# Two local-attention stages of an eight-stage model: instruction orders of the five engines written anew, and softmax row sums from ScalarE's accumulator

## The chip, the cores and the metric

The program runs on 8 cores of one Trainium2 chip; core c has batch element c (512 tokens of width 128) and its own copy of all weights, and the cores exchange nothing. Cores 0 to 3 are one die, 4 to 7 the other. The metric is device time in microseconds of the slowest core: median 1387.45 us of 3 runs (1378.77 to 1402.62).

Each core has TensorE (PE), VectorE (DVE), ScalarE (ACT), GpSimd (POOL) and SyncE, which issues the transfers. Each engine takes its own instructions strictly in the order of the program; semaphores tie the engines together.

## The reference

Eight blocks, each with a layer norm before and after and a residual, run one behind the other. The change lies in blocks 2 and 4, named `l0ffn` and `l1ffn`, which are whole local-attention transformers: `l0ffn` has 6 layers of 16 heads and a window of 32, `l1ffn` 2 layers of 8 heads and a window of 64. One layer (l1ffn's form, cut):

```python
h = shift_token(x)
q, k, v = jnp.split(h @ wqkv, 3, axis=-1)
q = l2norm(q) * qs
k = l2norm(k) * ksc
q, k = rotary_xpos(q, k)
sim = jnp.einsum('bhwid,bhwjd->bhwij', bq, bk)      # own window and the one before
sim = jnp.where(mask, -jnp.finfo(sim.dtype).max, sim)
attn = jax.nn.softmax(sim, axis=-1)
out = jnp.einsum('bhwij,bhwjd->bhwid', attn, bv)
x = x + o @ wo
h = shift_token(x)                                   # then layer norm * lg + lb
a, g = jnp.split(h @ w1 + b1, 2, axis=-1)
x = x + (a * jax.nn.gelu(g, approximate=False)) @ w2 + b2
```

## The kernel before, in words

Both blocks are one function, `local_layers` (L670). A layer's 512 tokens are cut into NC = 2 chunks of 256, so l0ffn is 12 half-layers and l1ffn 4; the index `i` counts them (CHUNKS = NC * DEPTH). A half-layer needs `y` of the half-layer two before it (its own tokens, L1059) and the keys, values and shifted token of the one just before.

For half-layer i the steps are, with the engine: `turn_input` (PE, L1121) transposes y; `keep_input` (ACT, L816) and `rest_of_input` (DVE, L973) split it into two parts; `project` u = 0..3 (PE, L1127; six products in l0ffn, three in l1ffn) gives queries (u even) and keys (u odd) of the two 128-token tiles in PSUM banks 0 to 3; `square` (ACT, L824), `norms` (DVE, L983), `root` (ACT, L830), `over_length` (DVE, L1011) give the lengths; `rotate` (DVE, L996 and L1002), `rotated` and `unit` (POOL, L783, L790) the turned unit vectors; `turn_unit` (PE, L1162) and `keep_turned` (ACT, L838) transpose them. Then for each group n of 8 heads (4 groups in l0ffn, 2 in l1ffn): `scores` (PE, L1177, L1183), `maximum` (DVE, L1015), `exponent` (ACT, L846, one instruction for each head), `sums` (DVE, L1020 the row sums, L1022 their reciprocal), the product with it on POOL (L799), `turn_probs` (PE, L1193), `keep_probs` (ACT, L853), `weigh_values` (PE, L1211), `keep_out` (ACT, L859). `project_values` m (PE, L1127; 8 in l0ffn, 4 in l1ffn) writes PSUM bank 7, and `keep_values` (DVE, L1027) empties it. The second part of the half-layer is `mix_heads` (PE, L1221), `add_attention` (DVE, L1031), `shift_tokens` (PE, L1230 to L1234), `moments` and `normalise` (DVE, L1037 to L1047) with `deviation` (ACT, L864) between them, `turn_normed` (PE, L1240), `keep_normed` (ACT, L870), `gate_and_up` (PE, L1247), `gelu` (ACT, L876), `hidden` (DVE, L1053), `down` (PE, L1258), `add_mlp` (DVE, L1059).

The order on each engine is written out by hand in the loops at the ends of `pool`, `act`, `dve` and `pe`: round i holds the attention of half-layer i, the second part of i - 1, and at its end the input and first projections of i + 1. ACT needs a table load where it changes between Exp, Sqrt and Gelu. At every second half-layer the weights turn: `upper_part` (ACT, L885), `split` (POOL, L774) and `tables` (POOL, L765, L767) prepare the next layer.

## Time and profile before

| | us |
|---|---|
| median of 3 runs | 1387.45 |
| the profiled execution | 1390.11 |
| its span on core 7, the slowest | 1388.3 |
| l0ffn on core 7, first transpose (139.6) to the start of the last add_mlp (814.65) | 675 |
| l1ffn on core 7, 913.5 to the start of the last add_mlp (1101.05) | 188 |

The page gives, for every engine, the time in which it was busy: PE 75%, DVE 59%, ACT 45%, POOL 40% of the span. PE's clock is written as a share of full speed: 1.00 is 2.4 GHz, 0.50 is 1.2 GHz. The view by stretches gives busy time and mean clock of a stretch; the view of waits says how long an engine stood idle before an instruction and what ended it; the timeline gives single instructions.

### The profile page before, as it was taken

The numbers are of one execution on the slowest core, as the hardware profiler recorded it, in microseconds if no ns is written. First come the engines' busy times: TensorE is split into PE (matmuls) and PEld (weight loads), VectorE is DVE, ScalarE is ACT, GpSimd is POOL, SyncE is SP. The second block draws the span as 40 slices with busy tenths as digits, with TensorE's granted clock in tenths as the row PEclk, the third lists the DMA queues.
The fourth block names the chain that finished last, engine by engine and source line by source line (L and its number), as shares of the span: only waits on it lengthen the run. The fifth ranks groups of instructions, "written<-read, shape, count | busy, mean of one in ns | idle before, by whom it ended". The sixth has DMA issues, their size and how long they took to land. (4 is left out here: it accounts for less than half of the span.)

```text
span 1388.3 us, 21680 instructions; the slowest of 8 cores (1370.3 to 1388.3 us)
## 1 busy us (share of the span) xinstructions
PE 1043.6 (75%) x8521; PEld 785.0 (57%) x8521; DVE 825.0 (59%) x1707; ACT 627.7 (45%) x1396; POOL 560.4 (40%) x414
## 2 busy tenths in 40 slices
PE   5995577878888878787878769957666786776852
PEld 4774455656666657566556555635444564564632
DVE  3663666666656566665575455345454248768967
ACT  3542446645555555654664627533544252122221
POOL 1441535635724635545555205443422124439100
PEclk9998789988777799898998989966899798888975
DMA  6001100110110100100000030010000210000000
GB/s 198 1 1 35 48 1 1 49 31 1 49 32 1 48 32 2 48 32 1 1 1 1 2 130 1 9 52 1 1 1 1 66 68 0 17 1 0 1 0 8
DMA packets 4613, 33.91 MB, mean 24 GB/s; under 512 B 416, under 2 KB 1440, under 8 KB 2080
## 3 DMA queue, kind: packets, MB, share of 16 engines
q1 hardware_dynamic: 4512, 32.51, 7.0%
q8 instruction: 69, 1.13, 0.3%
q14 instruction: 32, 0.26, 0.1%
HBM read 32.25 MB, written 0.26 MB: 23 GB/s over the span
## 5 line engine op out<-in xcount | busy, mean ns | idle before, releaser
L1127 PE MATMUL ps<-l0ffn_wqkv_upper,l0ffn_hT 128*96 128x512 f32 (+1 forms) x384 | 148.6, 472 | 87.1 <-DVE l0ffn_va L1027 42.1
L799 POOL TENSOR_TENSOR l0ffn_pr<-l0ffn_pr,l0ffn_rec 128x768 f32<-128x768 f32 x48 | 70.5, 1469 | 232.4 <-DVE l0ffn_rec L1022 232.4
L1127 PEld LDWEIGHTS ps<-l0ffn_wqkv_upper,l0ffn_hT 128*96 128x96 f32 (+1 forms) x384 | 65.6, 202 | 127.0 <-issue 76.0
L783 POOL TENSOR_TENSOR l0ffn_rq<-l0ffn_rq,l0ffn_r 128x1024 f32<-128x1024 f32 x48 | 114.4, 2384 | 50.6 <-DVE l0ffn_r L1002 50.6
L790 POOL TENSOR_TENSOR l0ffn_rq<-l0ffn_rq,l0ffn_rn 128x1024 f32<-128x1024 f32 x48 | 91.3, 1902 | 40.7 <-DVE l0ffn_rn L1011 37.8
L846 ACT ACTIVATE l0ffn_pr<-ps,l0ffn_negmax 128x96 f32<-128x96 f32 x384 | 94.6, 374 | 19.1 <-DVE l0ffn_negmax L1015 18.9
L853 ACT ACTIVATE l0ffn_pT<-ps 96x1024 f32<-96x1024 f32 x48 | 49.0, 1022 | 89.4 <-PE ps L1193 89.4
L824 ACT ACTIVATE l0ffn_squares<-ps 128x512 f32<-128x512 f32 x96 | 52.0, 594 | 82.3 <-PE ps L1127 82.3
L1027 DVE COPY l0ffn_va<-ps 96x512 f32<-96x512 f32 x96 | 65.7, 684 | 37.5 <-PE ps L1127 36.6
L983 DVE TENSOR_REDUCE l0ffn_n_or_least<-l0ffn_squares 128x16 f32<-128x1024 f32 x48 | 57.1, 1190 | 49.9 <-ACT l0ffn_squares L824 49.9
L1127 PE MATMUL ps<-l0ffn_wqkv_lower,l0ffn_hT 128*128 128x512 f32 (+1 forms) x192 | 86.5, 451 | 0.0
L1211 PE MATMUL ps<-l0ffn_pT,l0ffn_va 96*64 96x64 f32 x1536 | 64.4, 246 | 22.0 <-ACT l0ffn_norm L830 19.5
L1211 PEld LDWEIGHTS ps<-l0ffn_pT,l0ffn_va 96*64 96x64 f32 x1536 | 57.5, 158 | 39.6 <-ACT l0ffn_norm L830 24.1
L284 PE MATMUL ps<-ones,ident 128*128 128x128 f32 x288 | 44.8, 330 | 24.2 <-DVE bn_st L231 24.2
L1193 PE MATMUL ps<-ident,l0ffn_pr 128*96 128x128 f32 x384 | 61.3, 312 | 0.1
L1002 DVE TENSOR_TENSOR l0ffn_r<-ps,l0ffn_tables_scaled 128x512 f32<-128x512 f32 x96 | 61.3, 680 | 0.0
L1162 PE MATMUL ps<-ident,l0ffn_rq 128*128 128x128 f32 x384 | 57.5, 299 | 3.2 <-POOL l0ffn_rq L790 2.0
L996 DVE TENSOR_TENSOR l0ffn_rq<-ps,l0ffn_tables_scaled 128x1024 f32<-128x1024 f32 x48 | 57.8, 1203 | 0.4
L284 PEld LDWEIGHTS ps<-ones,ident 128*128 128x128 f32 x288 | 43.5, 243 | 25.3 <-issue 25.3
L1015 DVE TENSOR_REDUCE l0ffn_negmax<-ps 128x8 f32<-128x768 f32 x48 | 45.9, 955 | 17.5 <-PE ps L1183 17.5
L454 POOL TENSOR_TENSOR l0attn_pr<-l0attn_pr,l0attn_rec 128x512 f32<-128x512 f32 x32 | 33.3, 1040 | 54.3 <-DVE l0attn_rec L537 54.3
L1193 PEld LDWEIGHTS ps<-ident,l0ffn_pr 128*96 128x96 f32 x384 | 50.2, 145 | 8.3 <-issue 1.7
(461 smaller groups left out, 2628.5 us busy)
## 6 DMA issues: line engine op xcount, KB each, us to landing
weights<-in_l0ffn_qkv SPq DMA_DIRECT2D x6, 1600.0 KB, 7.9
weights<-in_l0ffn_rest SPq DMA_DIRECT2D x6, 1049.0 KB, 6.2
weights<-in_l2ffn SPq DMA_DIRECT2D x1, 2288.0 KB, 11.1
weights<-in_l3attn SPq DMA_DIRECT2D x1, 2209.0 KB, 16.7
weights<-in_l2attn SPq DMA_DIRECT2D x1, 1990.0 KB, 7.7
weights<-in_l0attn SPq DMA_DIRECT2D x1, 1712.0 KB, 10.5
weights<-in_l1ffn_qkv SPq DMA_DIRECT2D x2, 832.0 KB, 11.4
weights<-in_l1ffn_rest SPq DMA_DIRECT2D x2, 793.0 KB, 12.2
```

Source lines behind the costliest of these rows:

```text
L284: nc.tensor.matmul(C.ps[:, 0, 0:P], C.ident[:, :], C.ones[:, :], start=True, stop=True)
L783: nc.gpsimd.tensor_tensor(rq[:, u], rq[:, u], r2[:, u % 2], ALU.add).then_inc(*G(i, "rot", u))
L790: nc.gpsimd.tensor_tensor(v, v, rn[:, u % 2, :].unsqueeze(2).to_broadcast([P, H, E]), ALU.mult).then_inc(*G(i, "unit", u))
L799: nc.gpsimd.tensor_tensor(pr[:, n % 4], pr[:, n % 4], rec[:, n % 4, :].unsqueeze(2).to_broadcast([P, 8, NK]), ALU.mult).then_inc(*G(i, "pr ...
L846: nc.scalar.activation(pr[:, n % 4, h, :], score(n)[:, h // 4, h % 4, :], ACT.Exp, bias=nm[:, n % 4, h:h + 1]).then_inc(*A(i, "exp", n, h))
L996: nc.vector.tensor_tensor(dst, banks, cs.unsqueeze(1).to_broadcast([P, H, E]), ALU.mult).then_inc(*V(i, "cos", u))
L1002: last = nc.vector.tensor_tensor(dst[:, :, a:a + E // 2], banks[:, :, b:b + E // 2], sn[:, a:a + E // 2].unsqueeze(1).to_broadcast([P, H, ...
L1027: nc.vector.tensor_copy(va[0:NK, j, hf * 512:(hf + 1) * 512], C.bank(7, NK)).then_inc(*V(i, "va", m))
L1127: product = nc.tensor.matmul(out, hT[:, part, at:at + n], w[:, col:col + 512], start=(k == 0), stop=(k == 2))
L1162: product = nc.tensor.transpose(ps[:, 4 + c // 4, c % 4 * P:(c % 4 + 1) * P], rq[:, u, c * P:(c + 1) * P], C.ident[:, :])
L1193: product = nc.tensor.transpose(ps[0:NK, 4 + h // 4, h % 4 * P:(h % 4 + 1) * P], pr[:, n % 4, h, :], C.ident[:, :])
L1211: product = nc.tensor.matmul(ps[r:r + 64, 6, o:o + BQ], va[0:NK, 2 * t + b, v:v + E], pT[0:NK, n % 2, h % 2 * 4 + h // 2, b * BQ:(b + 1) * ...
```

## The change

The loops of all four compute engines are replaced by one loop body for l0ffn (HG == 2) and one for l1ffn. In each, a round holds work of three half-layers. Waits that followed from the order are handed to the steps as extra arguments (`past`, `hold`). Head groups and projections run in the order 1, 0, 3, 2 in l0ffn. The value projections stand singly between other steps. Each Exp gives its row sum (`accum_out`), and the DVE reduction of `sums` goes. `fetch` is a one-element instruction of the next function, which carries the table load; one before each of Sqrt, Gelu and Exp. In l1ffn `keep_turned(i + 1, 3)` now stands ahead of `exponent(i + 1, 0)`. `rotate` now comes ahead of `norms` for u = 0 and 1. The number of products on PE is the same. Core of the diff:

```diff
+    def past(results, i, *name):
+
+        return results.at(i, *name) if there(i) else None
+
+    def hold(eng, after):
+
+        for point in after:
+            if point:
+                eng.wait_ge(*point)
 
...
-        def exponent(i, n):
-
+        def exponent(i, n, *after):
+            hold(eng, after)
             eng.wait_ge(*V.at(i, "negmax", n))
-            if n >= 4:
-                eng.wait_ge(*PE.at(i, "pT", n - 4))
             for h in range(8):
                 nc.scalar.activation(pr[:, n % 4, h, :], score(n)[:, h // 4, h % 4, :], ACT.Exp,
-                                     bias=nm[:, n % 4, h:h + 1]).then_inc(*A(i, "exp", n, h))
-
-        def keep_probs(i, n):
+                                     bias=nm[:, n % 4, h:h + 1],
+                                     accum_out=sm[:, n % 4, h:h + 1]).then_inc(*A(i, "exp", n, h))
+
...
+        def fetch(i, k, function):
+
+            nc.scalar.activation(early[:, k:k + 1], C.ones[:, 0:1], function).then_inc(*A(i, "early", k))
...
+        if HG == 2:
+            for i in range(-2, CHUNKS + 0):
+                if there(i):
+                    exponent(i, 3)
+                    exponent(i, 2)
+                    fetch(i, 0, ACT.Sqrt)
+                if there(i + 1):
+                    square(i + 1, 1)
+                if there(i):
+                    keep_probs(i, 3)
+                    keep_out(i, 0)
+                if there(i + 1):
+                    square(i + 1, 0)
+                if there(i):
+                    keep_probs(i, 2)
+                    keep_out(i, 3)
+                    keep_out(i, 2)
+                if there(i + 1):
+                    root(i + 1, 1)
+                    square(i + 1, 3)
+                if turns(i):
+                    upper_part((i + 1) // NC, 2)
+                if there(i + 1):
+                    square(i + 1, 2, past(V, i + 1, "n2", 0))
+                    root(i + 1, 0)
+                if there(i):
+                    deviation(i)
+                if there(i + 1):
+                    keep_turned(i + 1, 1)
+                    root(i + 1, 3)
+                if there(i):
+                    keep_normed(i)
+                if there(i + 1):
+                    root(i + 1, 2)
+                    fetch(i + 1, 1, ACT.Gelu)
+                if there(i):
+                    gelu(i, 2)
+                if there(i + 1):
+                    keep_turned(i + 1, 0)
+                if there(i):
+                    gelu(i, 1)
+                    gelu(i, 0)
+                    fetch(i, 2, ACT.Exp)
+                if there(i + 1):
+                    exponent(i + 1, 1)
+                    exponent(i + 1, 0)
+                    keep_probs(i + 1, 1)
+                if turns(i + 1):
+                    upper_part((i + 2) // NC, 1)
+                if there(i + 1):
+                    keep_turned(i + 1, 3)
+                    keep_out(i + 1, 1)
+                    keep_turned(i + 1, 2)
+                if there(i + 2):
+                    keep_input(i + 2)
+                if turns(i + 1):
+                    upper_part((i + 2) // NC, 0)
+                if there(i + 1):
+                    keep_probs(i + 1, 0)
...
+                if there(i):
+                    keep_normed(i)
+                if there(i + 1):
+                    keep_turned(i + 1, 2)
+                if there(i):
+                    gelu(i, 0)
+                    gelu(i, 1)
+                if turns(i + 1):
+                    upper_part((i + 2) // NC, 0)
+                if there(i + 1):
+                    keep_turned(i + 1, 3)
+                if there(i):
+                    gelu(i, 2)
+                    fetch(i, 1, ACT.Exp)
+                if there(i + 1):
+                    exponent(i + 1, 0)
+                if there(i + 2):
+                    keep_input(i + 2)
+                if there(i + 1):
+                    exponent(i + 1, 1)
+                    fetch(i + 1, 2, ACT.Sqrt)
...
-        def sums(i, n):
+        def sums(i, n, *after):
+            hold(eng, after)
             eng.wait_ge(*A.at(i, "exp", n, 7))
-            nc.vector.tensor_reduce(sm[:, n % 4, :], pr[:, n % 4], AX, ALU.add).then_inc(*V(i, "sum", n))
-            eng.wait_ge(*V.last())
             nc.vector.reciprocal(rec[:, n % 4, :], sm[:, n % 4, :]).then_inc(*V(i, "rec", n))
...
+        if HG == 2:
+            for i in range(-2, CHUNKS + 0):
+                if there(i):
+                    project_values(i, 6, past(V, i, "va", 7))
+                    weigh_values(i, 0)
+                    project_values(i, 5, past(V, i, "va", 6))
+                if there(i + 1):
+                    project(i + 1, 1, past(A, i, "exp", 3, 7))
+                if there(i):
+                    project_values(i, 4, past(V, i, "va", 5))
+                    turn_probs(i, 3)
+                if there(i + 1):
+                    project(i + 1, 0, past(A, i, "exp", 2, 7))
+                if there(i):
+                    turn_probs(i, 2, past(A, i, "pT", 3))
+                    weigh_values(i, 3, past(A, i, "aoT", 0))
+                    mix_heads(i, 0, past(V, i, "va", 4))
+                    weigh_values(i, 2, past(A, i, "aoT", 3))
+                if there(i + 1):
+                    project(i + 1, 3, past(V, i + 1, "sin", 1))
+                if there(i):
+                    mix_heads(i, 1)
+                if there(i + 1):
+                    project(i + 1, 2, past(V, i + 1, "sin", 0))
+                if there(i):
+                    shift_tokens(i)
+                if there(i + 1):
+                    turn_unit(i + 1, 1)
+                if there(i):
+                    turn_normed(i)
+                    gate_and_up(i, 2)
+                if there(i + 1):
+                    turn_unit(i + 1, 0, past(A, i + 1, "qkT", 1))
+                if there(i):
+                    gate_and_up(i, 1)
+                    gate_and_up(i, 0, past(V, i, "hid", 2))
+                if there(i + 1):
+                    scores(i + 1, 1, past(V, i + 1, "sin", 3))
+                    scores(i + 1, 0, past(V, i + 1, "sin", 2))
+                    project_values(i + 1, 3, past(V, i, "hid", 0))
+                if there(i):
+                    down(i)
+                if there(i + 1):
+                    project_values(i + 1, 2, past(V, i + 1, "va", 3))
+                    turn_probs(i + 1, 1)
+                    project_values(i + 1, 1, past(V, i + 1, "va", 2))
+                    turn_unit(i + 1, 3, past(A, i + 1, "pT", 1))
+                    weigh_values(i + 1, 1, past(V, i, "y"))
+                    turn_unit(i + 1, 2, past(A, i + 1, "qkT", 3))
+                    project_values(i + 1, 0, past(V, i + 1, "va", 1))
+                if there(i + 2):
+                    turn_input(i + 2, past(A, i + 1, "aoT", 1))
+                if there(i + 1):
+                    scores(i + 1, 3)
+                    turn_probs(i + 1, 0)
+                    project_values(i + 1, 7, past(V, i + 1, "va", 0))
+                    scores(i + 1, 2)
```

What this does on ScalarE in l0ffn, around the end of a head group and the first squares of the next half-layer (pT is keep_probs, aoT keep_out, squares square, norm root, pr exponent, hT keep_input). Before:

```order
L853 ACTIVATE l0ffn_pT<-ps 96x1024
L846 ACTIVATE l0ffn_pr<-ps,l0ffn_negmax 128x96 x8
L853 ACTIVATE l0ffn_pT<-ps 96x1024
L816 ACTIVATE l0ffn_hT<-ps 64x256 x2
L885 ACTIVATE l0ffn_wqkv_upper<-weights 128x1024
L824 ACTIVATE l0ffn_squares<-ps 128x512 x2
L859 ACTIVATE l0ffn_aoT<-ps 128x4x128
L853 ACTIVATE l0ffn_pT<-ps 96x1024
L859 ACTIVATE l0ffn_aoT<-ps 128x4x128
L824 ACTIVATE l0ffn_squares<-ps 128x512 x2
L853 ACTIVATE l0ffn_pT<-ps 96x1024
L830 ACT_TABLE_LOAD
```

The change:

```order
L903 ACTIVATE l0ffn_pT<-ps 96x1024
L896 ACTIVATE l0ffn_pr,l0ffn_sm<-ps,l0ffn_negmax 128x96 x16
L942 ACT_TABLE_LOAD
L942 ACTIVATE l0ffn_early<-ones 128x1
L875 ACTIVATE l0ffn_squares<-ps 128x512 x2
L903 ACTIVATE l0ffn_pT<-ps 96x1024
L910 ACTIVATE l0ffn_aoT<-ps 128x4x128
L875 ACTIVATE l0ffn_squares<-ps 128x512 x2
L903 ACTIVATE l0ffn_pT<-ps 96x1024
L910 ACTIVATE l0ffn_aoT<-ps 128x4x128 x2
L881 ACTIVATE l0ffn_norm<-l0ffn_n 128x16
```

The last two groups of Exp of a half-layer now stand directly ahead of the table load and of the next half-layer's squares.

On TensorE in l0ffn, from the end of the value projections to the next half-layer's projections (hT with wqkv and 96 rows is project_values, with 128 rows project; pr is turn_probs, y turn_input). Before:

```order
L1193 MATMUL ps<-ident,l0ffn_pr 96x128 x8
L1127 MATMUL ps<-l0ffn_wqkv_upper,l0ffn_hT 96x512 x2
L1127 MATMUL ps<-l0ffn_wqkv_lower,l0ffn_hT 96x512
L1127 MATMUL ps<-l0ffn_wqkv_upper,l0ffn_hT 96x512 x2
L1127 MATMUL ps<-l0ffn_wqkv_lower,l0ffn_hT 96x512
L1127 MATMUL ps<-l0ffn_wqkv_upper,l0ffn_hT 96x512 x2
L1127 MATMUL ps<-l0ffn_wqkv_lower,l0ffn_hT 96x512
L1193 MATMUL ps<-ident,l0ffn_pr 96x128 x8
L1121 MATMUL ps<-ident,y 128x128 x2
L1127 MATMUL ps<-l0ffn_wqkv_upper,l0ffn_hT 128x512 x2
```

The change:

```order
L1281 MATMUL ps<-ident,y 128x128 x2
L1330 MATMUL ps<-l0ffn_mask,ident_bf 128x384 x2
L1336 MATMUL ps<-l0ffn_kT,l0ffn_qT 64x96 x16
L1346 MATMUL ps<-ident,l0ffn_pr 96x128 x8
L1287 MATMUL ps<-l0ffn_wqkv_upper,l0ffn_hT 96x512 x2
L1287 MATMUL ps<-l0ffn_wqkv_lower,l0ffn_hT 96x512
L1330 MATMUL ps<-l0ffn_mask,ident_bf 128x384 x2
L1336 MATMUL ps<-l0ffn_kT,l0ffn_qT 64x96 x16
L1287 MATMUL ps<-l0ffn_wqkv_upper,l0ffn_hT 96x512 x2
L1287 MATMUL ps<-l0ffn_wqkv_lower,l0ffn_hT 96x512
L1359 MATMUL ps<-l0ffn_pT,l0ffn_va 64x64 x16
```

Behind turn_input stood the first project at once; now two groups of scores, a turn_probs and several value projections stand between them.

On ScalarE in l1ffn, at the last key transposes (qT and kT are keep_turned, ge gelu). Before:

```order
L876 ACTIVATE l1ffn_ge<-ps,weights 128x256 x2
L838 ACTIVATE l1ffn_qT<-ps 128x4x128
L876 ACTIVATE l1ffn_ge<-ps,weights 85x256
L846 ACT_TABLE_LOAD
L846 ACTIVATE l1ffn_pr<-ps,l1ffn_negmax 128x128 x8
L838 ACTIVATE l1ffn_kT<-ps 128x4x128
```

The change:

```order
L930 ACTIVATE l1ffn_ge<-ps,weights 128x256 x2
L937 ACTIVATE l1ffn_wqkv_upper<-weights 128x512
L890 ACTIVATE l1ffn_kT<-ps 128x4x128
L930 ACTIVATE l1ffn_ge<-ps,weights 85x256
L942 ACT_TABLE_LOAD
L942 ACTIVATE l1ffn_early<-ones 128x1
L896 ACTIVATE l1ffn_pr,l1ffn_sm<-ps,l1ffn_negmax 128x128 x8
```

The key copy, for which the second group of scores waits, moved from behind the table load and the first Exp group to ahead of both.

## Rows read from the trace of the kernel before

**Rows 1.** The page, busy time, share of the span and instructions of each engine.

```profile
PE 1043.6 (75%) x8521; PEld 785.0 (57%) x8521; DVE 825.0 (59%) x1707; ACT 627.7 (45%) x1396; POOL 560.4 (40%) x414
```

**Rows 2.** Stretches of l0ffn: us; busy of PE, PEld, DVE, ACT, POOL; clock.

```profile
139.60:225.72 86.12, 62.57 (x569) 47.50 (x570) 54.59 (x89) 41.51 (x93) 40.78 (x20) 0.83 0.06 20
...
225.72:276.22 50.50, 39.16 (x443) 29.93 (x442) 33.53 (x58) 32.50 (x72) 32.85 (x21) 1.00 0.12 34
...
387.35:445.58 58.23, 49.40 (x443) 38.59 (x442) 33.81 (x58) 29.66 (x68) 22.89 (x12) 0.74 0.06 20
445.58:502.53 56.95, 47.07 (x443) 36.20 (x442) 33.70 (x59) 31.96 (x70) 32.86 (x21) 0.80 0.08 30
...
555.53:610.30 54.77, 44.00 (x443) 33.69 (x442) 33.53 (x58) 32.50 (x72) 32.91 (x21) 0.88 0.09 31
...
771.65:814.65 43.00, 31.66 (x316) 24.05 (x314) 15.35 (x30) 19.70 (x45) 5.88 (x4) 0.88 0.01 1
```

**Rows 3.** Stretches of l1ffn, the same columns, one for each of its four half-layers.

```profile
913.50:983.37 69.87, 47.73 (x335) 33.24 (x336) 33.56 (x76) 28.82 (x66) 22.55 (x18) 0.68 0.00 1
983.37:1026.76 43.39, 28.66 (x239) 21.12 (x238) 21.27 (x49) 22.12 (x51) 18.76 (x19) 0.84 0.00 1
1026.76:1067.57 40.81, 26.86 (x239) 20.42 (x238) 21.18 (x48) 19.65 (x46) 13.00 (x10) 0.92 0.00 1
1067.57:1101.05 33.48, 21.73 (x140) 16.50 (x138) 9.19 (x21) 10.33 (x17) 3.79 (x2) 0.75 0.00 0
```

**Rows 4.** PE's waits in three half-layers of l0ffn: us in total, times, longest.

```profile
PE ps L1127 <- DVE l0ffn_va L1027: 10.5, 12, 0.9
PE ps L1127 <- issue: 7.1, 3, 2.5
PE ps L1211 <- ACT l0ffn_norm L830: 5.3, 3, 1.8
PE ps L1240 <- DVE nb L1047: 2.9, 3, 1.0
PE ps L1127 <- DVE l0ffn_r L1002: 2.7, 3, 0.9
```

**Rows 5.** PE's waits in all of l1ffn.

```profile
PE ps L1177 <- ACT l1ffn_kT L838: 16.7, 5, 4.2
PE ps L1127 <- DVE l1ffn_va L1027: 10.8, 12, 1.0
PE ps L1211 <- ACT l1ffn_norm L830: 7.5, 3, 2.5
```

**Rows 6.** Timeline of ScalarE in l0attn: Exp with the accumulator, start and us.

```profile
61.21 0.47 ACT L485 ACTIVATE l0attn_pr<-ps,l0attn_nm 128x256 f32<-128x256 f32 x1 [1.16 <-DVE l0attn_nm L525]
61.58 0.19 ACT L485 ACTIVATION_READ_ACCUMULATOR l0attn_pr<-ps,l0attn_nm 128x1 f32 x1
61.67 0.47 ACT L485 ACTIVATE l0attn_pr<-ps,l0attn_nm 128x256 f32<-128x256 f32 x1
```

**Rows 7.** Timeline of ScalarE in l0ffn: a table load and a group of Exp.

```profile
252.89 1.28 ACT L830 ACT_TABLE_LOAD   x1
...
280.88 1.97 ACT L846 ACTIVATE l0ffn_pr<-ps,l0ffn_negmax 128x96 f32<-128x96 f32 x8 [1.66 <-DVE l0ffn_negmax L1015]
```

**Rows 8.** Timeline of VectorE in l0ffn: the row sums of one group.

```profile
277.52 0.94 DVE L1020 TENSOR_REDUCE l0ffn_sm<-l0ffn_pr 128x8 f32<-128x768 f32 x1
```

**Rows 9.** Clock in short stretches of l0ffn, columns as in Rows 2.

```profile
330.00:335.00 5.00, 4.13 (x33) 2.78 (x36) 2.74 (x5) 5.00 (x16) 0.60 (x1) 0.81 0.00 0
570.00:575.00 5.00, 2.69 (x10) 2.08 (x9) 2.00 (x4) 2.73 (x4) 2.69 (x7) 0.50 0.00 0
```

**Rows 10.** Timeline of VectorE and of PE: a rotate, and the projection released by it.

```profile
255.68 1.27 DVE L1002 TENSOR_TENSOR l0ffn_r<-ps,l0ffn_tables_scaled 128x512 f32<-128x512 f32 x2
...
257.11 0.70 PE L1127 MATMUL ps<-l0ffn_wqkv_upper,l0ffn_hT 128*128 128x512 f32 x2 [0.92 <-DVE l0ffn_r L1002]
```

More of the change, by code:

```diff
@@ L688, in local_layers @@
     PIECES = 2 * NU
-    step_of = [min(m // 2, NU - 2) + 1 for m in range(PIECES)]
     hid_rows = [min(P, HID - c * P) for c in range(HC)]
@@ new lines, in pool @@
+        if HG == 2:
+            for i in range(-1, CHUNKS + 0):
+                if there(i + 1):
+                    rotated(i + 1, 1)
+                    rotated(i + 1, 0)
+                    unit(i + 1, 1)
+                if turns(i):
+                    split((i + 1) // NC, 2)
+                if there(i + 1):
+                    unit(i + 1, 0)
+                    rotated(i + 1, 3)
+                    rotated(i + 1, 2)
+                    weigh(i + 1, 1)
+                    unit(i + 1, 3)
+                    unit(i + 1, 2)
+                    weigh(i + 1, 0)
+                if turns(i + 1):
+                    tables((i + 2) // NC)
+                    split((i + 2) // NC, 1)
+                    split((i + 2) // NC, 0)
+                if there(i + 1):
+                    weigh(i + 1, 3)
+                    weigh(i + 1, 2)
+        else:
+            for i in range(0, CHUNKS + 1):
+                if there(i):
+                    rotated(i, 0)
+                    rotated(i, 1)
+                    unit(i, 0)
+                    unit(i, 1)
+                    rotated(i, 2)
+                    unit(i, 2)
+                    rotated(i, 3)
+                    unit(i, 3)
+                if turns(i):
+                    tables((i + 1) // NC)
+                    split((i + 1) // NC, 0)
+                if turns(i - 1):
+                    split(i // NC, 2)
+                if turns(i):
+                    split((i + 1) // NC, 1)
+                if there(i):
+                    weigh(i, 0)
+                    weigh(i, 1)
@@ L1214, in weigh_values, with mix_heads @@
             product.then_inc(*PE(i, "O", n))
-        def mix_heads(i, t):
+        def mix_heads(i, t, *after):
+            hold(eng, after)
             wo = layers[i // NC]["wo"]
             eng.wait_ge(*loaded(f"rest_{i // NC}"))
-            eng.wait_ge(*A.at(i, "aoT", NU - 1))
+            for n in range(t * HG, (t + 1) * HG):
+                eng.wait_ge(*A.at(i, "aoT", n))
             for c in range(CH):
@@ L1249, in gate_and_up, with down @@
             product.then_inc(*PE(i, "gate_up", c))
-        def down(i):
+        def down(i, *after):
+            hold(eng, after)
             w2 = layers[i // NC]["w2"]
-            eng.wait_ge(*V.at(i, "hid", HC - 1))
+            for c in range(HC):
+                eng.wait_ge(*V.at(i, "hid", c))
             for t in range(CT):
```

561 lines of the change are left out of this document (289 added, 272 removed).

## The prediction

> **What bounds the kernel now.** I read the page first: TensorE is the busiest engine with 75% of the span, VectorE follows with 59% [rows 1]. Those are averages over eight blocks, and the change touches two of them, so the next view is the one by stretches, cut at each add_mlp of the slowest core. One full half-layer of l0ffn takes 50.50 us where the clock was 1.00 (2.4 GHz) throughout, and 54.77, 56.95 and 58.23 us at mean clocks of 0.88, 0.80 and 0.74 [rows 2]. The reader is to see that PE's busy time goes with the clock (39.16, 44.00, 47.07, 49.40 us) while the rest of the time hardly does: 11.3, 10.8, 9.9 and 8.8 us in which PE stands idle. No other engine has more than 34 us in such a half-layer. So the bound is TensorE plus its own gaps, and only the gaps are to be had. In l1ffn the two full half-layers take 43.39 and 40.81 us with PE busy for 28.66 and 26.86, so there the gaps are a third: 14.7 and 14.0 us [rows 3].
>
> The view of waits says what the gaps are. In three half-layers of l0ffn [rows 4]: four times in each PE waits 0.87 us for a value copy, as the value projections stand behind one another and share one PSUM bank (3.5 us a half-layer); 2.4 us for the split of the next input, as the first projection stands right behind turn_input; 1.8 us behind a table load of ScalarE; 1.0 and 0.9 us for the layer norm and for a rotate. In l1ffn [rows 5]: 4.2 us at a time for the last key copy, which stands behind a table load and eight Exp on ScalarE (16.7 us in all), 10.8 us for value copies, 2.5 us three times behind the table load for Sqrt.
>
> **The change, part by part.**
>
> *Value projections apart.* Eight in l0ffn, four in l1ffn, each now with other PE work of about 0.9 us or more behind it nearly everywhere. The copy is hidden as long as VectorE is free to make it; where VectorE is in a rotate or waits for an Exp group, the next value projection waits. I keep 1 of the 3.5 us.
>
> *Input earlier.* Between turn_input and the first project stand two groups of scores, one turn_probs, one weigh_values and several value projections, over 5 us of PE work, against a wait of 2.4 us: it goes.
>
> *Table loads fetched ahead.* A load takes 1.28 us in the trace [rows 7], and I take that. In l0ffn the load for Sqrt now stands ahead of the first squares, behind two Exp groups; the 1.8 us wait at weigh_values goes, but squares of the next half-layer start later than before. The Trainium skill (ScalarE: Activation LUTs, What ACT_TABLE_LOAD costs) adds a drain of about 1.38 us to every switch, 2.66 us in all; by that the three loads of a half-layer would add some 4 us to the ring laid out below. What the timeline shows here is a load that starts as the instruction before it ends and takes 1.28 us, so it speaks against the drain.
>
> *Row sums from the accumulator.* The reduction goes from VectorE: 0.94 us [rows 8] for each group, 3.8 us in a half-layer, and with it 0.94 us between the last Exp and the product on GpSimd. On ScalarE each Exp gets a read of the accumulator. In l0attn, where the form is in use, Exp starts at 61.21, the read at 61.58 and the next Exp at 61.67 [rows 6]: the read takes 0.19 us, of which 0.09 are its own. So 32 reads add 2.9 us to ScalarE in a half-layer, from 32.5 to about 36 us with the extra one-element instructions. Bounds: nothing (hidden) to 0.19 us each, 6 us; I take 0.09, the same instruction's spacing. A group of eight goes from 1.97 [rows 7] to 2.7 us.
>
> *The new order laid out.* I wrote the order of one full round of l0ffn down with the durations of the 1.00 stretch and let each instruction start when its engine and its inputs are free. With the first project of the next half-layer at 0: Exp groups 3 and 2 end at -1.0 and 1.6; table load until 3.1; squares of u = 1 until 4.2; turn_probs 2 waits until 5.3 for the copy before it (PE idle 0.5 to 1 us); mix_heads, weigh_values and projections until 15.3, PE full; layer norm result turned at 18.2 (1.2 us idle); hnT to gate_and_up 0.7 us; scores until 25.9; value projections and down to 28.7 with 0.7 us idle; the Exp groups 1 and 0 until 31.0; y at 31.3; turn_probs 1 at 30.3; scores 3 and 2 until 40.9; Exp 3 until 42.6; the next first project at 43.6. PE is idle in it for 4.4 us against 11.3. VectorE has 29.7 us of work in the 43.6, ScalarE 36, GpSimd at most 33 [rows 2]; in the half-layers with turning weights ScalarE's three copies and GpSimd's splits fit in their gaps. So the gaps left are about 4.5 us, and I use that with the clock as it was: at 0.88, 44.0 + 4.5 = 48.5 us a half-layer.
>
> *Sum.* l0ffn: ten full half-layers took 771.65 - 225.72 = 545.9 us, now 485: -61. The first one (86.12 us, of which PE idle 23.5): its chain alone in the new order is 3.3 to the first project, some 37 for the round without a predecessor and 31.3 to y, 71.6, and 3.5 for its clock of 0.83: 75, -11. The last (43.00): 12.3 + 22 and 4 for clock, 38, -5. l1ffn: by the same laying out a round is 26 us at clock 1.00, PE work 23 of it. At 0.84 to 0.92 PE was busy for 28.66 and 26.86, and 3 us of gaps make 31: -12 and -10. The first half-layer, at a clock of 0.68, falls from 69.87 to 60 by its key copy (4.2), its value copies (2.7) and the reduction and input (3); the last from 33.48 to 27 by the same. Together -39. All: -116 us. Against the profiled execution's 1390.11 that is 1274; the median shown, 1387.45, lies 2.7 lower, so the forecast is 1271 us.
>
> **The rivals.** A measurement of this kernel tells 2%, 28 us, from no change.
>
> *The gaps go and so do the cold stretches (chance 0.20).* In short stretches the clock was 0.50 (1.2 GHz) where PE had 2.7 us of work in 5 [rows 9], behind the very waits that go. If the mean clock rises to 0.95, a half-layer is about 41.2 + 4.5 = 45.7: l0ffn -101, with ends; in l1ffn 28 a half-layer, -48. Result 1387 - 149 = 1238. For: PE's gaps are no longer than 1.2 us in my layout. Against: the clock was 0.81 in whole stretches with PE 83% busy [rows 9], which no gap explains.
>
> *The clock is held down by the denser work (0.17).* At 330 to 335 us PE worked 4.13 of 5 us at 0.81 [rows 9], and the half-layers around there took 57 to 58 us. If the slowest core is at 0.80 all through, a half-layer is 47.1 + 4.5 = 51.6: -23 for ten of them from the mean of 54.6, -10 at the ends; l1ffn 34 a half-layer, -30. Result 1387 - 63 = 1324. The Trainium skill (TensorE: Matmul & The Clock Gate, Seeing it yourself) has a current limit at 13/16 of the clock once three cores of a die run dense matmuls; the 0.81 in the trace agrees with it, and this change makes all eight cores denser.
>
> *Gaps close only by half (0.13).* The layout has some sixty hand-overs; in the trace a rotate ends at 256.95 and PE starts at 257.11 [rows 10], 0.16 us later, and I allowed 0.1. If the ring through ScalarE comes out 4 us longer, gaps are 8.5: 52.5 a half-layer, -21 and -10; l1ffn -20. Result 1336.
>
> *Slower: the ring becomes the bound (0.05).* Place: ScalarE in l0ffn, Exp 3, Exp 2, load, squares, from there VectorE's rotate, GpSimd, turn_unit, key copy, scores, maximum, back to Exp, one queue that serves two half-layers. It decides when this ring exceeds the 54.6 us of now, 11 us over my layout: about 0.3 us more for each of the 32 Exp with its read, or one missed turn of a queue in each round. Price: at 58 us a half-layer, +35 in l0ffn and +5 in l1ffn, 1427. Against it stands the 0.09 of rows 6.
>
> *It does nothing measurable (0.05):* the gaps move to places I laid out as full, 53 to 55 us a half-layer, 1370 to 1385.
>
> **How the numbers follow.** The forecast has 0.40, the rivals 0.20, 0.17, 0.13, 0.05 and 0.05. The range takes the forecast with its unknowns (reads 0 to 0.19 us, gaps 3 to 6), the clock freed and the clock held: 1230 to 1328, about 0.8. Faster by over 2% (under 1360): 0.90 from the first four cases; within 2% 0.05; slower 0.05.
>
> **What would show it.** The stretch between two add_mlp of l0ffn: 46 to 50 us, PE busy as before at the same clock, PE idle 4 to 6 us. PE's waits for value copies below 1.5 us a half-layer, none over 1.5 us behind turn_input. Reads of the accumulator 0.2 us long and 0.09 apart; ScalarE at about 36 us a half-layer. In l1ffn no wait for the last key copy over 1 us, rounds of 28 to 32 us. It would be wrong if PE's idle time a half-layer stays over 8 us, if the mean clock falls below 0.80, or if ScalarE's queue shows squares that wait long behind Exp groups.

## The result: 1231.8 us, 11% faster, and 39 us below the forecast

The changed kernel takes 1231.82 us (median of 4 runs) where the kernel before, on the same chip, takes 1385.38: a ratio of 0.890, 95% interval 0.885 to 0.895. The forecast was 1271 us in a range of 1230 to 1328; the result lies at its lower end, beside the rival in which the cold stretches go too (1238). In some executions one die's clock is lower and the time longer (1291.73 us among these four): ratios and intervals, here and below, leave these out and medians hold them, so the ratio is what counts where the two differ, most of all with ten filling products (a median of 1397.5 us, and 1362.8 and 1364.4 without them) and in the baseline of the last experiment (1398.9, and 1382.0 without them).

The page of the changed kernel, busy time and share of the span for each engine, is to be held against [rows 1]:

```profile
span 1229.5 us, 22091 instructions; the slowest of 8 cores (1214.6 to 1229.5 us)
...
PE 994.3 (81%) x8521; PEld 754.9 (61%) x8521; DVE 766.0 (62%) x1651; ACT 670.8 (55%) x1880; POOL 560.0 (46%) x414
```

PE carries out the same 8521 products in 49 us less. Nothing was taken away from it; a product's time depends on the clock. So part of the gain is not closed gaps. The view by stretches says how much. Stretches are cut at each add_mlp, with the columns of [rows 2]; the first stretch of either stage, two full half-layers, all ten in one row, the last one, and the same of l1ffn:

```profile
139.60:220.90 81.30, 62.65 (x565) 47.14 (x566) 51.88 (x87) 47.91 (x152) 39.86 (x23) 0.81 0.06 21
220.90:264.10 43.20, 38.90 (x445) 30.25 (x443) 29.36 (x55) 35.03 (x104) 32.94 (x22) 1.00 0.13 40
264.10:308.60 44.50, 40.21 (x445) 31.70 (x443) 29.41 (x55) 32.30 (x102) 22.82 (x13) 0.96 0.08 26
220.90:664.65 443.75, 400.93 (x4423) 314.83 (x4421) 294.08 (x541) 337.61 (x1025) 278.75 (x166) 0.97 0.09 26
664.65:702.51 37.86, 29.58 (x321) 22.25 (x319) 10.29 (x24) 20.61 (x53) 7.28 (x5) 0.91 0.01 2
800.60:851.40 50.80, 38.50 (x339) 27.35 (x339) 30.62 (x76) 32.79 (x93) 26.80 (x26) 0.85 0.00 1
851.40:878.58 27.18, 23.03 (x239) 18.01 (x238) 18.38 (x47) 21.02 (x61) 13.97 (x11) 1.00 0.01 1
878.58:905.60 27.02, 23.07 (x239) 17.89 (x238) 18.39 (x46) 20.83 (x63) 12.93 (x10) 1.00 0.01 2
905.60:930.89 25.29, 16.16 (x137) 11.88 (x135) 7.28 (x18) 14.37 (x38) 3.79 (x2) 0.93 0.00 1
```

For the kernel before, the ten full half-layers on its slowest core, 7 (the stretch that the prediction's sum starts from), and then on its core 1:

```profile
225.72:771.65 545.93, 442.77 (x4421) 339.69 (x4420) 335.92 (x581) 310.74 (x687) 278.82 (x165) 0.87 0.07 21
224.91:754.53 529.62, 425.13 (x4421) 326.70 (x4420) 335.29 (x580) 310.42 (x686) 278.93 (x165) 0.92 0.07 22
```

Subtract PE's busy time from the length in all of them. On the slowest cores PE stood idle for 103.2 us before and for 42.8 now: 60 us of gaps closed, where the sum had 58. PE's busy time fell from 442.8 to 400.9, as the mean clock rose from 0.87 to 0.97: another 42 us, for which the sum had 3. But not all of these 42 us are the change's doing. Core 1 of the kernel before has nearly the same idle time (104.5 us) and is busy for 17.6 us less, as only cores 6 and 7 had the clock of 0.81 of [rows 9] in l0ffn. Against core 1 the gaps gave 62 us and the clock 24; the other 18 us are a loss that lay on the slowest core before and lies elsewhere now, as the last blocks show below. In l1ffn's two full half-layers (84.2 us in [rows 3], 54.2 now) the gaps gave 20.6 us and the clock 9.4.

PE's waits in three half-layers of l0ffn (us in total, times, longest), to be held against [rows 4], and in all of l1ffn for the key copies, to be held against [rows 5]:

```profile
PE ps L1391 <- DVE nb L1151: 3.7, 3, 1.2
PE ps L1399 <- ACT l0ffn_hnT L923: 2.1, 3, 0.7
PE ps L1287 <- DVE l0ffn_hid L1158: 1.8, 3, 0.6
PE ps L1346 <- ACT l0ffn_pT L903: 1.7, 3, 0.6
PE ps L1287 <- DVE l0ffn_va L1127: 1.4, 3, 0.5
```

```profile
PE ps L1314 <- ACT l1ffn_kT L890: 4.2, 4, 1.2
```

The wait for value copies fell from 3.5 us a half-layer to 0.5, those behind turn_input and for Sqrt are gone, and none of the waits in these half-layers is longer than 1.2 us. (The one behind turn_input stood in [rows 4] as "issue". That it was for the input's split, the timeline of the kernel before shows on core 1: rest_of_input ends at 294.03, and PE starts at 294.13.)

```profile
293.15 0.88 DVE L973 TENSOR_TENSOR l0ffn_hT<-ps,l0ffn_hT 64x256 fp32r<-64x256 f32 x2 [2.74 <-ACT l0ffn_hT L816]
294.13 0.71 PE L1127 MATMUL ps<-l0ffn_wqkv_upper,l0ffn_hT 128*128 128x512 f32 x2 [2.39 <-issue]
```

The longest wait, for the layer norm's result nb, matters below.

Not all moved down. The last blocks, in which the change touches nothing, took 298.6 us on this core and 283.9 on core 7 of the same execution. One stretch of 20 us in them, on cores 1, 2 and 7:

```profile
950.00:970.00 20.00, 17.82 (x85) 12.75 (x83) 5.96 (x9) 12.38 (x17) 2.37 (x1) 0.81 0.00 1
950.00:970.00 20.00, 16.87 (x96) 12.24 (x95) 7.08 (x10) 14.37 (x21) 2.78 (x1) 1.00 0.00 1
950.00:970.00 20.00, 16.86 (x95) 12.24 (x95) 7.09 (x10) 14.03 (x20) 2.79 (x1) 1.00 0.00 1
```

The 0.81 that [rows 9] showed in the middle of l0ffn stood in this execution in the last blocks of cores 0, 1, 4 and 5. The slowest core's sum is then: l0ffn -112, l1ffn -57, last blocks +11 (298.6 against 287.2), together -158; its span fell by 158.8. On core 1, which had no 0.81 in l0ffn before, l0ffn gives -94 instead of -112.

### The profile page after: what moved, and what is told of

It reads as the page before. It is cut to its first block and busy times, and to the rows that moved or that the text cites. A ratio compares the mean times of both kernels' runs of the same rounds, so it can differ in the third digit from the quotient of the medians.

```text
span 1229.5 us, 22091 instructions; the slowest of 8 cores (1214.6 to 1229.5 us)
## 1 busy us (share of the span) xinstructions
PE 994.3 (81%) x8521; PEld 754.9 (61%) x8521; DVE 766.0 (62%) x1651; ACT 670.8 (55%) x1880; POOL 560.0 (46%) x414
## 5 line engine op out<-in xcount | busy, mean ns | idle before, releaser
L1287 PE MATMUL ps<-l0ffn_wqkv_upper,l0ffn_hT 128*96 128x512 f32 (+1 forms) x384 | 133.6, 430 | 21.2 <-DVE l0ffn_hid L1158 6.6
L896 ACT ACTIVATE l0ffn_pr<-ps,l0ffn_negmax 128x96 f32<-128x96 f32 x384 | 123.4, 363 | 4.1 <-DVE l0ffn_negmax L1115 4.1
L896 ACT ACTIVATION_READ_ACCUMULATOR l0ffn_pr<-ps,l0ffn_negmax 128x1 f32 x384 | 88.5, 230 | 0.0
L1287 PEld LDWEIGHTS ps<-l0ffn_wqkv_upper,l0ffn_hT 128*96 128x96 f32 (+1 forms) x384 | 60.8, 181 | 38.0 <-DVE l0ffn_va L1127 9.9
L1287 PE MATMUL ps<-l0ffn_wqkv_lower,l0ffn_hT 128*128 128x512 f32 (+1 forms) x192 | 77.0, 401 | 0.0
L1314 PE MATMUL ps<-ident,l0ffn_rq 128*128 128x128 f32 x384 | 61.4, 312 | 8.8 <-ACT l0ffn_pT L903 4.6
L1314 PEld LDWEIGHTS ps<-ident,l0ffn_rq 128*128 128x128 f32 x384 | 51.7, 163 | 20.2 <-ACT l0ffn_pT L903 10.2
L1346 PE MATMUL ps<-ident,l0ffn_pr 128*96 128x128 f32 x384 | 52.1, 279 | 8.1 <-ACT l0ffn_pT L903 7.5
```

Of the source, the lines that this page charges most:

```text
L896: nc.scalar.activation(pr[:, n % 4, h, :], score(n)[:, h // 4, h % 4, :], ACT.Exp, bias=nm[:, n % 4, h:h + 1], accum_out=sm[:, n % 4, h:h ...
L1287: product = nc.tensor.matmul(out, hT[:, part, at:at + n], w[:, col:col + 512], start=(k == 0), stop=(k == 2))
L1314: product = nc.tensor.transpose(ps[:, 4 + c // 4, c % 4 * P:(c % 4 + 1) * P], rq[:, u, c * P:(c + 1) * P], C.ident[:, :])
```

## The experiments

Each kernel ran beside the kernel before on its chip, and its ratio is to that one. The medians of the kernel before were 1385.12 us (one stage alone, row sums, 18 filling products), 1381.51 (five products, packed values, earlier split, the first of the last section), 1381.49 (ten products, no load for Sqrt, the second of the last section) and 1398.9 (all together). The kernels so ran on several chips, and a difference between two of their medians is only as good as their ratios. Half-layers are quoted as us@mean clock.

**One stage alone.** The changed program with l1ffn by the old function.

```diff
-    return local_layers(nc, C, plan, start, "l1ffn", HEADS1, DEPTH1, WIN1)
+    return local_layers_old(nc, C, plan, start, "l1ffn", HEADS1, DEPTH1, WIN1)
```

> The new loops in l0ffn alone; l1ffn is the function of before. If the two stages gain apart from one another: l1ffn takes its 188 us again instead of 131, so about 1232 + 55 = 1287 us. If the new l0ffn brings most by what it does to the clock of the whole run, the l1ffn of before would run at a higher clock than in before and the time would be 1270 or less.

Measured: 1288.19 us, ratio 0.931 (0.925 to 0.936). So l1ffn's order is worth 56 us and l0ffn's 97 against the 1385.12 of its baseline; in proportion l1ffn gained more, as its gaps were a third of its time. The trace's -57 for l1ffn agrees, and l0ffn's 97 agree with the -94 of core 1.

**The row sums, taken out of the change and put alone into the old order.** In the first kernel VectorE sums again in the new order (the diff); the second is the kernel before with the accumulator in place of VectorE's sums and nothing else (the same lines the other way).

```diff
-                                     bias=nm[:, n % 4, h:h + 1],
-                                     accum_out=sm[:, n % 4, h:h + 1]).then_inc(*A(i, "exp", n, h))
+                                     bias=nm[:, n % 4, h:h + 1]).then_inc(*A(i, "exp", n, h))
...
+            nc.vector.tensor_reduce(sm[:, n % 4, :], pr[:, n % 4], AX, ALU.add).then_inc(*V(i, "sum", n))
+            eng.wait_ge(*V.last())
```

> The changed kernel, with the row sums taken by VectorE again and Exp without the accumulator. Theory (the order alone brings the gain): VectorE has 15 us to spare in 44, ScalarE gets back 0.6 us a group, so the next squares start 1.3 us earlier, against 0.94 us more between Exp and the product on GpSimd; a half-layer stays at 44.4 us within 0.6, 1225 to 1240 us. Rival (the accumulator is a part of the gain): every one of four groups is 0.94 us later on the way to turn_probs, 1 to 2 us more a half-layer, 1250 us or more.

> The kernel before with the row sums from ScalarE's accumulator, its order untouched. Theory: 3.8 us of VectorE work a half-layer were hidden, the wait at turn_probs shortens a little: 1372 to 1385 us. Rival (the accumulator is a main term): 1350 or less.

Measured: 1216.88 us (ratio 0.879, 0.873 to 0.886) for the first, which is 15 us faster than the change; 1386.78 (1.002, 0.998 to 1.006) for the second. The intervals of the first and of the change touch, but the rows part them: the ten full half-layers of l0ffn took 429.6 to 434.8 us by core, against 442.7 to 443.8. So the accumulator gave nothing in the old order, and costs in l0ffn of the new one as it stands. Two half-layers of l0ffn in the new order with VectorE's sums:

```profile
351.60:394.36 42.76, 38.68 (x444) 30.29 (x443) 32.93 (x59) 29.51 (x69) 22.86 (x13) 1.00 0.08 27
394.36:437.06 42.70, 38.72 (x444) 30.32 (x443) 33.05 (x59) 32.48 (x72) 32.95 (x22) 1.00 0.13 40
```

At clock 1.00 the round is 42.7 instead of 43.2 us: the 33 us of VectorE are still hidden, and ScalarE has 2.8 us less work. Besides, only two to six of the ten half-layers, by core, came at 0.96, where with the accumulator all but one or two did. In l1ffn it is the other way: on six cores one or both full half-layers took 28.4 to 28.7@0.94, where the accumulator has 27.0 to 27.2@1.00 on all eight. The timeline of ScalarE in the changed kernel shows the price of a read, start and us:

```profile
408.69 0.34 ACT L896 ACTIVATE l0ffn_pr<-ps,l0ffn_negmax 128x96 f32<-128x96 f32 x1
408.91 0.21 ACT L896 ACTIVATION_READ_ACCUMULATOR l0ffn_pr<-ps,l0ffn_negmax 128x1 f32 x1
409.00 0.35 ACT L896 ACTIVATE l0ffn_pr<-ps,l0ffn_negmax 128x96 f32<-128x96 f32 x1
```

The next Exp starts 0.09 us after the read, as in l0attn [rows 6]. The size was right; that it lies on the ring was in the layout, but not weighed against leaving it out.

**The gap before the first projection, filled in the old order.** The kernel before with products whose result nobody uses, first 18 of them (FILL), then 10. They stand ahead of the wait for the input's split, which for that moves behind the wait for the Exp group.

```diff
-            eng.wait_ge(*V.at(i, "hT", 1))
...
+            if u == 0 and i >= 1:
+                for _ in range(FILL):
+                    nc.tensor.matmul(C.ps[:, 0, 0:P], C.ident[:, :], C.ones[:, :], start=True, stop=True)
+            eng.wait_ge(*V.at(i, "hT", 1))
```

> The kernel before with 18 products of 128 columns of no use put on PE between turn_input and the first project of the next half-layer, where it stood idle 2.4 us. They do no work of the kernel. Theory (the cold stretches of before followed these gaps, and their end is the part of the gain that I left out): the clock in l0ffn rises from 0.87-0.92 to 0.95 or more, a half-layer falls from 54 to 51.5 us, 1345 to 1360 us. Rival (the clock does not hang on this gap, only the removed idle time counts): clock and time as before, 1380 to 1395.

> The old order with 10 instead of 18 products in the wait ahead of the first project. The 18 took 4.5 us in each half-layer of l0ffn in their run, 0.25 each, against a gap of 2.4 to 2.9, so they pushed the work behind them by about 2 us; ten take 2.5 and should fit. Theory, that this gap lowers the clock in the old order: the half-layers of l0ffn at a mean clock of 0.93 to 0.95 instead of 0.90 to 0.91 without a longer round, 51.5 to 52.5 us instead of 53.3, so -8 to -18 us for the kernel, about 1370. Rival, that the clock comes from the other gaps (value copies, table load): clock 0.90 and no change, 1381 to 1386.

Measured: 1409.17 us (ratio 1.013, 1.001 to 1.026) with 18, which speaks against the theory as written. Its rows say why it decided little: the 18 took 4.2 to 4.8 us a half-layer in a gap of 2.4, so they pushed work back. With 10 the ratio is 0.986 (0.980 to 0.993). The ten full half-layers on core 1 with 18 and with 10, to be held against the 529.62 us of the kernel before on that core, at a clock of 0.92:

```profile
225.88:761.90 536.02, 454.31 (x4781) 360.71 (x4780) 335.28 (x580) 310.97 (x687) 279.20 (x165) 0.95 0.06 22
```

```profile
222.12:740.64 518.52, 433.27 (x4621) 338.29 (x4620) 335.31 (x580) 310.81 (x687) 279.04 (x165) 0.96 0.06 22
```

The clock rose from 0.92 to 0.95 and 0.96. Where the products fit the gap, the kernel does more work and takes 11 us less in this stage on core 1 (8 to 16 us less on the others, against the 529.6 to 530 us of the cores that had no 0.81). The executions that the ratio counts, 1362.8 and 1364.4 us, are 17 to 19 us below 1381.49, at the upper end of the 8 to 18 expected. So this gap was behind a part of the half-speed stretches of the old order; at 0.96 not all of them are gone, and which gaps are behind the rest was not tried.

**The 1.2 us gap, filled in the new order.** Five such products ahead of turn_normed in l0ffn.

```diff
         def turn_normed(i, *after):
             hold(eng, after)
+            if HG == 2 and there(i + 1):
+                for _ in range(FILL):        # FILL = 5
+                    nc.tensor.matmul(ps[:, 6, 0:P], C.ident[:, :], C.ones[:, :], start=True, stop=True)
```

> The changed kernel with five products of 128 columns (about 0.21 us each, as the eighteen of the run with the filled gap in the old order cost 3.9 us at a mean clock of 0.97) issued in each round of l0ffn ahead of turn_normed, in the 1.23 us in which TensorE waits for nb. Theory, that the one stretch at 0.50 in each half-layer comes from that gap: the stretch goes, the half-layers of 44.5 us at 0.96 become 43.2 to 43.4 at 1.00, l0ffn falls by 10 to 12 us, and the kernel is faster by that, about 1221 us, by doing more. Rival, that the stretch has another cause: half-layers stay at 44.5 to 45 us and the time is 1232 to 1238.

Measured: 1210.57 us (1209.1 to 1212.3), ratio 0.877 (0.875 to 0.879). First the changed kernel around that wait, in stretches of 2.5 us, then the same place with the products:

```profile
427.70:430.20 2.50, 1.31 (x6) 0.79 (x7) 2.46 (x5) 1.72 (x5) 1.32 (x1) 0.94 1.03 271
430.20:432.70 2.50, 2.50 (x11) 2.25 (x10) 2.50 (x5) 1.53 (x4) 0.83 (x1) 0.50 0.87 328
432.70:435.20 2.50, 2.50 (x22) 1.80 (x24) 1.81 (x3) 1.81 (x3) 2.16 (x2) 0.88 0.17 63
```

```profile
421.70:424.20 2.50, 1.67 (x10) 1.04 (x9) 2.46 (x5) 1.72 (x5) 1.32 (x1) 1.00 0.50 128
424.20:426.70 2.50, 2.43 (x16) 1.89 (x14) 2.50 (x5) 2.49 (x5) 0.83 (x1) 1.00 0.91 353
```

PE waits for nb, works for 1.31 of 2.5 us, and then runs at 0.50: full occupation, half the speed. With the products (1.28 us for five in the timeline, in a gap of 1.23) the stretch at 0.50 is gone, and so in every full half-layer of l0ffn on all eight cores:

```profile
348.37:391.58 43.21, 40.00 (x455) 31.35 (x453) 29.39 (x55) 32.13 (x102) 22.80 (x13) 1.00 0.08 27
391.58:434.85 43.27, 40.05 (x455) 31.41 (x453) 29.34 (x55) 35.11 (x105) 32.86 (x22) 1.00 0.11 40
```

That is 469.3 us on core 1 for the stage behind its first half-layer instead of 481.6. The theory's number, 10 to 12, is met by the trace (12.3). The 21 us between the medians are more than that: the first half-layer took 2 us less on core 1, and the last blocks 287 to 291 us with no 298 among them. Why, no run here settles.

**Value projections packed again.** Three of the eight in one block.

```diff
                     project_values(i, 6, past(V, i, "va", 7))
-                    weigh_values(i, 0)
                     project_values(i, 5, past(V, i, "va", 6))
+                    project_values(i, 4, past(V, i, "va", 5))
+                    weigh_values(i, 0)
...
-                    project_values(i, 4, past(V, i, "va", 5))
```

> The changed kernel with the value projections 6, 5 and 4 of l0ffn issued back to back in one block instead of apart, so that two copies on VectorE stand between them as before the change. Theory of the waits alone: 2 x 0.87 us more idle a half-layer, 1.7 us, twelve times, +20 us, 1252. Theory with the clock: the added idle time brings a second stretch at 0.50 in part of the half-layers, +1.3 us more in each, up to 1267. Rival, that the place of the value projections is worth little as VectorE has 15 us free in a half-layer and the other work moves up: within 5 us of 1232.

Measured: 1243.45 us, ratio 0.900 (0.898 to 0.903): 12 us slower than the change, between the rival's 5 us and the 20 of the waits alone. Two neighbouring half-layers:

```profile
363.49:408.01 44.52, 39.19 (x445) 30.04 (x443) 29.29 (x55) 32.25 (x102) 22.83 (x13) 1.00 0.07 26
408.01:455.65 47.64, 42.30 (x445) 32.66 (x443) 29.33 (x55) 35.48 (x105) 32.92 (x22) 0.93 0.10 36
```

Idle time rose by 1.0 us (5.3 against 4.3), not 1.7, and the round at clock 1.00 by 1.3. About every second half-layer then pays 3.1 us for a longer stretch at half speed, while the other pays none. l0ffn behind its first half-layer took 499.6 us on core 1, +18; of the 17 in its ten full half-layers 13 are the rounds' own 1.3 and 4 the clock.

**The first split earlier.** In the changed kernel the first value projection waits for it:

```profile
171.01 1.17 PE L1287 MATMUL ps<-l0ffn_wqkv_upper,l0ffn_hT 128*96 128x512 f32 x2 [3.34 <-DVE l0ffn_wqkv_lower L1068]
```

```diff
-                if i + 1 == 0:
-                    split(2)
...
+                if i + 2 == 0:
+                    split(2)
                 if there(i + 2):
                     rotate(i + 2, 1, past(A, i + 2, "sq", 1, halves - 1))
```

> The changed kernel with one instruction moved: the split of the value weights of the first layer stands ahead of the first rotates on VectorE, not behind the sums of its first groups. In the trace of the changed kernel the first value projection waited 3.34 us for it. Theory: the first half-layer of l0ffn, 81.3 us, falls by 2 to 3.3 us and the kernel by as much, 1229. Rival: the rotates behind it start later by the 1.18 us that it takes, and the first half-layer falls by under 1 us.

Measured: 1222.32 us, ratio 0.885 (0.882 to 0.888). The first half-layer of l0ffn took 78.4 us on core 1 instead of 81.3, as the theory had it; the rest of the stages is unchanged (444.4 for ten, 27.2 and 27.1). The interval touches that of the change (0.885 to 0.895), so the rows carry this, and not the medians: the further 6 us of those come from the last blocks again (at most 291.5 us on any core, against 298.6).

**No early load for Sqrt.** Left out in both stages.

```diff
                     exponent(i, 3)
                     exponent(i, 2)
-                    fetch(i, 0, ACT.Sqrt)
...
                     exponent(i + 1, 1)
-                    fetch(i + 1, 2, ACT.Sqrt)
```

> The changed kernel without the one-element Sqrt that fetches ScalarE's table ahead; the 1.28 us load then starts with the first root. Theory that the fetch ahead matters: the load ends later by up to 1.28 us ahead of root, the rotates' reciprocal, turn_unit and the scores behind it, 0.5 to 1.3 us a half-layer in l0ffn and l1ffn, +8 to +20 us: 1240 to 1252. Rival: ScalarE waited 2.47 us ahead of that root (at 420.71 in the trace), so the load is hidden there without a fetch: within 3 us of the changed kernel.

Measured: 1209.32 us, ratio 0.874 (0.870 to 0.878): faster, which neither side had. ScalarE, first in the changed kernel, then without the fetch:

```profile
412.01 1.28 ACT L942 ACT_TABLE_LOAD   x1
413.30 0.20 ACT L942 ACTIVATE l0ffn_early<-ones 128x1 f32<-128x1 f32 x1
413.41 1.07 ACT L875 ACTIVATE l0ffn_squares<-ps 128x512 f32<-128x512 f32 x2
```

```profile
409.40 1.09 ACT L875 ACTIVATE l0ffn_squares<-ps 128x512 f32<-128x512 f32 x2
...
417.41 0.60 ACT L910 ACTIVATE l0ffn_aoT<-ps 128x512 f32<-128x512 f32 x1 [2.46 <-PE ps L1357]
418.02 1.28 ACT L881 ACT_TABLE_LOAD   x1
```

The fetch stood between the Exp groups and the squares, where everything behind waits; without it the load falls behind a wait of 2.46 us for PE. Half-layers went to 42.4@1.00 and 43.7@0.96 in l0ffn and to 25.8 and 25.7 in l1ffn. So the ring of the slower rival (Exp, load, squares, rotate, back to Exp) does count in the round: 1.5 us taken out of it (the load and its one-element Sqrt) shortened the round at clock 1.00 by 0.8 in l0ffn and by 1.4 in l1ffn. It does so at 43 us, and not at the 55 and more at which that rival saw it.

**All together.** First VectorE's sums in l0ffn alone with the earlier split; then also the five products; then also no fetch for Sqrt, in both stages.

> New order, row sums on VectorE in l0ffn (43.3 us a half-layer in that run against 44.4 with the accumulator) and from the accumulator in l1ffn (27.1 against 28.1), with the first split earlier as in its own run. If the parts add: l0ffn about 467 to 471 us behind its first half-layer, l1ffn 79.5 behind its own, so 3 us below the run with VectorE's sums in both stages (1216.9) and another 2 for the split: 1212. If the clock's stretches do not go with the stage's own order but fall as they will, between 1210 and 1225.

> The kernel with row sums on VectorE in l0ffn, from the accumulator in l1ffn, the first split earlier, and the five products ahead of turn_normed in each round of l0ffn. If the stretch at 0.50 in l0ffn comes from the gap there whichever engine makes the sums: all ten half-layers at 42.7 us and 1.00 (before, two to seven of them at 44.0 and 0.96), 464 us behind the first one, 2 to 7 us less than without the products: 1205 to 1211. Rival, that the products push later work here, since the round is shorter: half-layers of 43.0 to 43.5, 1210 to 1216.

> The kernel with row sums on VectorE in l0ffn, the first split earlier and the gap ahead of turn_normed filled, and now also without the one-element Sqrt between the Exp groups and the squares, in both stages. The ring that sets the half-layer runs from the Exp groups over that load of 1.28 us and the squares; in the run without it the half-layers fell by 0.8 us at clock 1.00 in l0ffn (43.2 to 42.4) and by 1.4 in l1ffn. If that adds to the rest: 41.9 us a half-layer instead of 42.7 in l0ffn, ten times and twice at the ends, and 25.7 in l1ffn, twice, so 11 to 13 us below the run without this step (1204.0): 1192. Rival, that with 2.9 us of idle time left and the sums on VectorE other hand-overs hold the round: 42.4 to 42.7 us in l0ffn, only l1ffn gains, 1199 to 1203.

Measured: 1213.72 us (0.878, 0.872 to 0.883), 1204.03 (0.872, 0.866 to 0.878) and 1195.60 (0.866, 0.864 to 0.868). The products brought all ten half-layers to 42.7@1.00. The last step gave nothing in l0ffn:

```profile
343.19:385.97 42.78, 39.80 (x455) 31.44 (x453) 33.03 (x59) 29.48 (x68) 22.88 (x13) 1.00 0.08 27
385.97:428.70 42.73, 39.84 (x455) 31.49 (x453) 33.14 (x60) 32.44 (x71) 32.87 (x22) 1.00 0.11 40
```

Here other hand-overs hold the round, as the rival had it; what they are was not tried. But the round with the accumulator and without the fetch was 42.4 us at clock 1.00, shorter than these 42.7. So VectorE's sums are the better choice in l0ffn only with the fetch in place, and the combination left open is accumulator, no fetch and the filled gap. The last kernel's full half-layers in l1ffn fell to 25.9 and 25.7, and 1195.6 us is the fastest kernel of this study, 2.7% below the change by their ratios.

**What was not tried alone.** The work put between turn_input and the first projection, the order of the head groups, rotate ahead of norms, and the key copy ahead of Exp in l1ffn. That their waits went is seen in the rows; what each is worth by itself is not shown.

## Why the prediction held, and which step failed

The time lies 1.8 us inside the range, and the range reached so low only because it took in a rival's case; the forecast itself was missed by 39 us. The span of the slowest core fell by 159 us where the sum had 116. The difference: ten full half-layers of l0ffn 41 us below the sum and l1ffn 19 below it, against 6 us too much hoped for in l0ffn's first half-layer and 11 that came back at the end of the program. That 1231.8 lies only 6 us from the rival's 1238 is luck in part: its stages fell by more than that rival had (112 and 57 us for 101 and 48), and the 11 us took back about half of that.

- **Gaps in l0ffn: right.** Forecast 4.4 us idle and 43.6 us a half-layer at clock 1.00; measured 4.3 and 43.2. Closed gaps: 60 us against 58 (the sum's 61 holds 3 us of busy time, as it took 44.0 us a half-layer where the ten have 44.3). This and the closed waits are the part in which the forecast's mechanism held.
- **The clock: the failed step.** The prediction used the layout "with the clock as it was: at 0.88", 48.5 us. It was 0.96 to 1.00 and the half-layer 43.2 to 44.5. This term was put at nothing (3 us, by the rounding of the mean) and was worth 42 us in ten half-layers between the slowest cores, and 9 in l1ffn. The prediction had named one cause, half-speed stretches behind the very waits that go, as a rival of 0.20 with 45.7 us a half-layer, and set against it the 0.81 of [rows 9], "which no gap explains". The runs show both, and that they have to be kept apart. Of the 42 us, 18 are the stretch at 0.81, which no gap explains indeed: in l0ffn it lay on cores 6 and 7 alone and was gone from there afterwards. The other 24 are half-speed stretches. Core 1 of the kernel before had no 0.81 in l0ffn and still came to a mean of 0.92, so the 0.81 was no reason to keep the clock as it was. That filling a gap gives clock back is shown twice, in the new order and in the old.
- **The clock held down by denser work: not in these stages.** The mean rose on all cores. Where 0.81 came, it came in the last blocks. The Trainium skill (TensorE: Matmul & The Clock Gate, Seeing it yourself) has a current limit at 13/16 of the clock, which takes the whole die. The 0.81 agrees with the level; with the whole die it does not, as core 1 stood at 0.81 and core 2 of the same die at 1.00 in the same 20 us, and the measurement decides. (This rival's sum has a slip: from a mean of 54.6 us to 51.6 it is 30 us for ten half-layers and not 23, so its time is 1317 and not 1324.)
- **First half-layers: off in both directions.** l0ffn's fell by 4.8 us, not 11. One reason is shown: PE waited 3.34 us for a split that stands on VectorE behind a reciprocal that waits for an Exp group; moving it gave 2.9. The layout had not followed VectorE's queue there. In l1ffn it fell by 19, not 10; its clock went from 0.68 to 0.85, and 9 of the 19 us are PE's busy time (47.7 to 38.5), part of the same missed term.
- **Last half-layer: right** (-5.1 against -5), in l1ffn -8.2 against -6.5.
- **Full half-layers of l1ffn:** 27.1 against 31, for the clock (1.00 where 0.84 to 0.92 stood) and with 4.0 to 4.2 us idle where 3 was laid out.
- **Key copies in l1ffn: just off.** "No wait over 1 us" was too much; the longest wait for kT is 1.2 us, against 4.2.
- **Accumulator: right in size, wrong in use.** 0.09 us a read; ScalarE at 32.3 to 35.3 us a half-layer where 36 was expected. But with the fetch for Sqrt in place, sums on VectorE are worth more in l0ffn.
- **The early table loads: half right.** The wait of 1.8 us went, and the loads took 1.28 us with the next instruction behind them at once (412.01, then 413.30), so the drain that the Trainium skill adds (ScalarE: Activation LUTs, What ACT_TABLE_LOAD costs) did not show here either. But the load itself was put on the ring, at 0.8 us a half-layer in l0ffn and 1.4 in l1ffn.
- **The end of the program: not in the sum.** Untouched blocks ended 11 us later on the slowest core.

## What to carry to other kernels

Split a stage's time into TensorE idle time and busy time at its granted clock, and read both also on a core that has no stretch at 0.81, beside the slowest: if busy time is above what the same products took at clock 1.00, ask which gap stands ahead of each half-speed stretch, and price the gap and the stretch together. A gap that can't be closed can be filled with idle products, but only as many as fit it. An instruction fetched or moved "early" is only free if it isn't put between two steps of a ring that the round waits for.

## What was not expected of the hardware

- A wait of 1.23 us, with PE busy for 1.31 us of the 2.5 around it, was followed by a stretch at 0.50 that cost 1.3 us more; after 1.0 us more idle time in the round, it cost 3.1 us in every second round and none in the others. The loss is not proportional to the idle time.
- The same untouched last blocks took from 283.1 to 300.7 us on different cores and in different kernels. In every profile with 297 us or more there, these cores had stood at 0.81 for 120 us or more of them. It comes to neighbouring pairs of cores (0 and 1 with 4 and 5 in the changed kernel, 6 and 7 in the middle of l0ffn before), and which it is changes from kernel to kernel. It costs the slowest core 11 us here and 18 there, about 1% of this program, which is as much as several of the experiments above are worth.
- An idle fp32 product of 128 columns took 0.23 to 0.27 us (eighteen 4.2 to 4.8, ten 2.4 to 2.95, five 1.28).
